# Slots by parts of 128 ranks, smaller routing groups, an attention in two halves and a staged first expert pair

### Which function is being tuned?

```python
xn = layernorm(x)                                  # 2048 tokens of 128
y = x + attn(xn) + ffn(xn)

# attn: two gated linear scans (fwd, bwd) over sequences of 256 tokens
xg = gelu(xn)
for d in (fwd, bwd):
    p = xg @ Wx + bx
    gate_x, gate_a = sigmoid(p @ Wgx + bgx), sigmoid(p @ Wga + bga)
    a = gate_a * sigmoid(a_logit)
    h_d = linear_scan(a, sqrt(1 - a*a) * (gate_x * p))
attn = gelu((h_f @ Wo_f + bo_f + h_b @ Wo_b + bo_b) / 2 + xn) @ ld_W + ld_b + xn

# ffn: 16 experts, top 2, capacity 320 tokens an expert
probs = sigmoid(xn @ gate_w.T); top_vals, sel = top_k(probs, 2)
weights = top_vals / (sum(top_vals) + 1e-6)
rank = cumsum(one_hot(sel)) at sel - 1             # in token order; over 320 is dropped
h = gelu(padded[e] @ w1[e]);  out[e] = h @ w2[e]   # 128 -> 256 -> 128
ffn = sum over k of weights * out[slot]
```

### What does the change do?

There are four routing groups (2, 2, 4 and 8 tiles), and x arrives in five loads instead of four. A slot's address is now part, expert, rank within the part: `slot_rows` has three parts of 16 x 128 rows, is emptied by three DMAs, and a scatter waits only for the parts that its tile can reach. The two experts of a token come from VectorE's `max` and `max_index`; normalising writes both copies of a row at once. Attention runs gates of chunks 0 and 1, their roots and scans, then the same of chunks 2 and 3. The first expert pair is loaded, transposed, multiplied and returned in stages of a tile.

```diff
-    GROUPS = [(0, 4), (4, 12), (12, 16)]
+    GROUPS = [(0, 2), (2, 4), (4, 8), (8, 16)]
+    LOADS = [(0, 2), (2, 4), (4, 8), (8, 12), (12, 16)]
...
-    NSLOT = E * CAP
+    PARTS = -(-CAP // P)
+    NSLOT = PARTS * E * P
...
@@ sync
+            load_x(0)
             sp.dma_start(wgate[:], w_gate).then_inc(s_wgate, 16)
+            load_x(2)
+            load_x(4)
             sp.wait_ge(s_empty, 2)
+            empty_slots(0)
+            empty_slots(1)
             sp.dma_start(watt[:], ...).then_inc(s_wts, 16)
             sp.dma_start(cols[:], cols_in).then_inc(s_wts, 16)
+            empty_slots(2)
...
+            def load_rows(it, r):
+                for g in range(SHARED):
+                    load_full(q, r, g, s_xe[r])
+                load_part(q, r, s_xe[r])
...
+            for g in range(SHARED):
+                sp.dma_start(xe[:, 0, g, :], by_expert[:, 0, g, :]).then_inc(s_xe_early[g], 16)
@@ gpsimd
-            pool.wait_ge(s_slots_empty, 16)
             for g, (start, end) in enumerate(GROUPS):
                 pool.wait_ge(s_slot, g + 1)
-                pool.wait_ge(s_rows2, end // TC)
                 for j in range(start, end):
+                    if j < PARTS:
+                        pool.wait_ge(s_slots_empty[j], 16)
...
+            pool.wait_ge(s_y_early, 1)
+            return_tile(0, 0)
+            pool.wait_ge(s_y_early, 2)
+            return_tile(0, 1)
+            pool.wait_ge(s_y, 3)
+            return_tile(0, 2)
@@ scalar
             gates(0)
...
+            gates(1)
             project(2)
-            gates(1)
+            load_table(ACT.Sqrt)
+            norms(0)
+            norms(1)
+            load_table(ACT.Sigmoid)
             project(3)
             gates(2)
             gates(3)
-            norms(0)
-            norms(1)
+            square(2)
+            square(3)
+            load_table(ACT.Sqrt)
             norms(2)
-            square(3)
             norms(3)
@@ vector, choose(g)
-                for k, src in enumerate((logit, logit2)):
-                    ... (best, hit, hit * keys, key, chosen, logit2: six steps a choice)
+                for j in range(js.start, js.stop):
+                    last = nc.vector.max(top[:, j, :], logit[:, j, :])
+                for j in range(js.start, js.stop):
+                    last = nc.vector.max_index(top_id[:, j, :], top[:, j, :], logit[:, j, :])
+                nc.vector.tensor_tensor(chosen[...], expert_id, top_id, ALU.is_equal)
                 nc.vector.tensor_tensor(mask[:, js, :], chosen[:, 0, js, :], chosen[:, 1, js, :],
                                         ALU.add).then_inc(s_mask, 1)
@@ vector, the attention
-                    if c < NC - 1:
+                    if c < NC // 2:
                         (norm = decay * decay)
...
+            scan(0)
+            scan(1)
             decays(2)
             decays(3)
+            scan(2)
+            scan(3)
@@ tensor, the first pair
+            early_transposes(0)
+            early_transposes(1)
             pe.wait_ge(s_g, NC)
+            for n in range(SHARED):
+                early_up(0, early_up_ps[n], slice(n * P, (n + 1) * P)).then_inc(s_up_early, 1)
+            early_transposes(2)
+            for n in range(SHARED):
+                pe.wait_ge(s_gelu_early, n + 1)
+                early_down(n, 0, n).then_inc(s_down_early, 1)
...
             with pe.Fori(1, NP // 2 - 1) as it:
                 up(it, 0)
                 up(it, 1)
+                down(it, 0)
                 transpose_rows(it, 1)
-                down(it, 0)
                 down(it, 1)
```

More of the change, by code:

```diff
@@ L51, in rglru_moe @@
     NP = E // 2
+    SHARED = CAP // P
+    EARLY = [(0, 1), (1, SHARED), (SHARED, PT)]
     EPS = 1e-5
@@ L130, in rglru_moe @@
         ps = ctx.enter_context(nc.psum_tensor("ps", [P, 8, 512], fp32))
-        s_x = [sem(f"s_x{c}") for c in range(NC)]
+        s_x = [sem(f"s_x{i}") for i in range(len(LOADS))]
         s_wts = sem("s_wts")
@@ L137, in rglru_moe @@
         s_empty = sem("s_empty")
-        s_slots_empty = sem("s_slots_empty")
+        s_slots_empty = [sem(f"s_slots_empty{i}") for i in range(PARTS)]
+        s_ldb = sem("s_ldb")
         s_zeroed = sem("s_zeroed")
@@ L147, in rglru_moe @@
         s_rstd = sem("s_rstd")
-        s_xn = [sem(f"s_xn{c}") for c in range(NC)]
-        s_xnt_ps = [sem(f"s_xnt_ps{c}") for c in range(NC)]
+        s_xn = [sem(f"s_xn{i}") for i in range(len(LOADS))]
+        s_xnt_ps = sem("s_xnt_ps")
         s_xnt = sem("s_xnt")
@@ L178, in rglru_moe @@
         s_xe = [sem(f"s_xe{r}") for r in range(2)]
-        s_xe_first = sem("s_xe_first")
-        s_xet_first_ps = sem("s_xet_first_ps")
+        s_xe_early = [sem(f"s_xe_early{i}") for i in range(3)]
+        s_xet_early_ps = sem("s_xet_early_ps")
+        s_xet_early = sem("s_xet_early")
+        s_up_early = sem("s_up_early")
+        s_gelu_early = sem("s_gelu_early")
+        s_down_early = sem("s_down_early")
+        s_full = sem("s_full")
+        s_y_early = sem("s_y_early")
         s_xet_ps = sem("s_xet_ps")
@@ L211, in rglru_moe, with xnt_bank @@
         OUT = [0, 1, 4, 5]
-        NORM = [2, 6]
+        NORM = [6, None, 2, 6]
+        IN = [6, 6, 2, 6]
+        def xnt_bank(i):
+            start, end = LOADS[i]
+            return ps[:, GATE[start // TC], start % TC * P:start % TC * P + (end - start) * P]
         def route_ps(g, part):
@@ L222, in rglru_moe, with result_ps, early_result_ps @@
         LD = [0, 1, 2, 3]
+        EARLY_T = [6, XE_T, XE_T + 1]
+        EARLY_UP = [4, 5]
+        EARLY_HALF = [2, 3]
+        EARLY_RES = {0: (7, 0), 1: (6, 0), 2: (6, 1), 3: (7, 1), 4: (7, 2)}
+        early_up_ps = [bank(b, FB * P).rearrange("p (b n) -> p b n", n=P) for b in EARLY_UP]
+        early_half_ps = [bank(b, FB * HALF).rearrange("p (b n) -> p b n", n=HALF) for b in EARLY_HALF]
+        def result_ps(tile):
+            b, n = (RES[0], tile) if tile < SHARED else (RES[1], tile - SHARED)
+            return ps[:, b, n * P:(n + 1) * P]
+        def early_result_ps(start, end):
+            b, n = EARLY_RES[start]
+            return ps[:, b, n * P:(n + end - start) * P]
         xet_ps = ps[:, XE_T:XE_T + 2, :].rearrange("p b n -> p (b n)")[:, 0:PT * P]
@@ L228, in _, with load_x, empty_slots @@
         def _(sp):
-            for c in (0, 2, 3):
-                sp.dma_start(x[:, c * TC:(c + 1) * TC, :], x_ap[:, c * TC:(c + 1) * TC, :]).then_inc(s_x[c], 16)
+            def load_x(i):
+                start, end = LOADS[i]
+                sp.dma_start(x[:, start:end, :], x_ap[:, start:end, :]).then_inc(s_x[i], 16)
+            def empty_slots(i):
+                sp.dma_start(slot_rows[i * E * P:(i + 1) * E * P, :].rearrange("(p a n) r -> p a (n r)", p=P, n=ER),
+                             empty_rows[:].rearrange("p n r -> p (n r)").unsqueeze(1).to_broadcast(
+                                 [P, E // ER, ER * ROW])).then_inc(s_slots_empty[i], 16)
@@ new lines, in _, with load_full, load_part @@
+            by_expert = slot_rows.rearrange("(g e p) r -> p e g r", g=PARTS, p=P)
+            def load_full(q, r, g, done):
+                sp.dma_start(xe[:, r, :, :].rearrange("p (e g) r -> p e g r", e=2)[:, :, g, :],
+                             by_expert[:, bass.ds(q * 2, 2), g, :]).then_inc(done, 16)
+            def load_part(q, r, done):
+                for o in range(2):
+                    sp.dma_start(xe[o * HALF:(o + 1) * HALF, r, SHARED, :],
+                                 by_expert[0:HALF, bass.ds(q * 2 + o, 1), SHARED, :].rearrange(
+                                     "p e r -> p (e r)")).then_inc(done, 16)
@@ L343, in _, with return_tile, return_pair @@
             pool.wait_ge(s_zeroed, 16)
-            with pool.Fori(0, NP // 2) as it:
-                for r in range(2):
[L346 to L354, removed]
+            def return_tile(r, n):
+                pool.indirect_dma_start(
+                    choice_rows, bass.IndirectOffsetOnAxis(tags[:, r, n:n + 1], 0),
+                    ye[:, r, n, :], None, bounds_check=last_id, oob_is_err=False).then_inc(s_back[r], 16)
+            def return_pair(it, r):
+                for n in range(PT):
+                    if n in (0, 2):
+                        pool.wait_ge(s_y, it * 4 + 2 * r + (3 if n == 0 else 4))
+                        pool.sem_inc(s_turn, 1)
+                    return_tile(r, n)
+            pool.wait_ge(s_tags, 1)
+            pool.wait_ge(s_y_early, 1)
[3 more added lines that the diff above has]
+            pool.wait_ge(s_y, 3)
+            pool.sem_inc(s_turn, 1)
+            return_tile(0, 2)
+            pool.wait_ge(s_y, 4)
+            pool.sem_inc(s_turn, 1)
+            for n in range(3, PT):
+                return_tile(0, n)
+            return_pair(0, 1)
+            with pool.Fori(1, NP // 2) as it:
+                for r in range(2):
+                    return_pair(it, r)
         @block.scalar
         def _(act):
```

(225 more changed lines are left out.)

296 lines of the change are left out of this document (130 added, 166 removed).

### What did one profiled run look like?

One profiled execution on the slowest core, in us unless ns is written; L12 is line 12 of the kernel. 1 busy time (PEld: TensorE's weight loads), 2 busy tenths in 40 slices (PEclk: granted clock), 3 DMA queues, 4 the chain that ended last, 5 costly groups with the idle time before them and its releaser, 6 DMA issues.

```text
span 137.7 us, 1965 instructions
## 1 busy us (share of the span) xinstructions
PE 117.7 (85%) x581; PEld 74.5 (54%) x581; DVE 76.1 (55%) x224; ACT 59.5 (43%) x104; POOL 75.4 (55%) x93
## 2 busy tenths in 40 slices
PE   0949899979989946664999999989969999999981
PEld 0237683533434311111688987969758777654570
DVE  4597766796899599982642633516061505110282
ACT  4037798976576945916123042140404294000031
POOL 6111137777777777830005877777777777780000
PEclk9999999999999999999599999999999999999999
DMA  3899994741211111117323827558464111112994
GB/s 111 245 397 289 321 413 159 163 164 60 62 50 46 58 48 48 58 37 185 103 94 108 255 80 253 193 158 250 139 193 135 48 57 43 36 45 60 343 360 155
DMA packets 17207, 20.73 MB, mean 151 GB/s; under 512 B 2318, under 2 KB 12688, under 8 KB 17200
## 3 DMA queue, kind: packets, MB, share of 16 engines
q1 hardware_dynamic: 9248, 10.41, 24.5%
q10 hardware_dynamic: 5648, 6.03, 14.0%
q0 software_dynamic: 2304, 4.21, 9.2%
HBM read 10.65 MB, written 10.52 MB: 154 GB/s over the span
## 4 chain that ended last, share of the span: by engine, by line
POOL 26%; issue 24%; DMA 17%; PE 17%; DVE 10%; POOLq 2%; ACTq 1%; ACT 0%; DVEq 0%; SPq 0%
POOL slot_rows L337 16%; POOL choice_rows L352 10%; PE ps L901 6%; DMA choice_rows<-ye,tags 6%; PE ps L913 6%; DMA back<-choice_rows 5%; DMA x<-x_d 3%; DMA xe<-slot_rows 2%; DMA slot_rows<-rows,slot 2%; PE ps L777 1%; DVE ye L713 1%; PE ps L787 1%; DVE stats L556 1%; PE ps L891 1%; DVE rows L568 1%
## 5 line engine op out<-in xcount | busy, mean ns | idle before, releaser
L352 POOL DMA_INDIRECT choice_rows<-ye,tags x40 | 39.1, 977 | 25.0 <-DVE ye L714 14.6
L337 POOL DMA_INDIRECT slot_rows<-rows,slot x32 | 31.5, 985 | 12.6 <-issue 12.6
L489 ACT ACTIVATE hid<-ps 128x640 f32<-128x640 f32 x16 | 11.3, 703 | 34.4 <-PE ps L901 34.4
L913 PE MATMUL ps<-w,hid 128*128 128x128 f32 x192 | 22.7, 275 | 0.0
L913 PEld LDWEIGHTS ps<-w,hid 128*128 128x128 f32 x192 | 22.1, 192 | 0.2 <-issue 0.2
L901 PE MATMUL ps<-xe_t,w 128*128 128x320 f32 x64 | 20.4, 465 | 2.0 <-DVE xe_t L703 1.1
L813 PE MATMUL ps<-ones 128*128 128x512 bf16 x50 | 14.5, 438 | 3.2 <-POOL ones L313 3.2
L901 PEld LDWEIGHTS ps<-xe_t,w 128*128 128x128 f32 x64 | 12.5, 206 | 6.9 <-issue 2.4
L806 PE MATMUL ps<-proj,watt 128*128 128x512 f32 x32 | 14.7, 603 | 1.2 <-DVE gate_x L655 1.1
L718 DVE COPY tags<-xe 128x5 int32<-128x5 int32 x8 | 1.5, 193 | 20.4 <-SPq L267 20.4
L806 PEld LDWEIGHTS ps<-proj,watt 128*128 128x128 f32 x32 | 5.5, 189 | 9.6 <-issue 7.0
(11 more groups left out here) (99 smaller groups left out, 167.5 us busy)
## 6 DMA issues: line engine op xcount, KB each, us to landing
w<-w_d ACTq DMA_DIRECT2D x16, 256.0 KB, 3.5
slot_rows<-empty_rows SPq DMA_DIRECT2D x1, 2580.0 KB, 13.8
xe<-slot_rows SPq DMA_DIRECT2D x7, 322.5 KB, 3.7
choice_rows<-zeros SPq DMA_DIRECT2D x1, 2048.0 KB, 15.1
back<-choice_rows SPq DMA_DIRECT2D x4, 256.0 KB, 5.4
back<-choice_rows ACTq DMA_DIRECT2D x4, 256.0 KB, 5.9
x<-x_d SPq DMA_DIRECT2D x3, 256.0 KB, 5.2
choice_rows<-ye,tags POOLq DMA_INDIRECT x40
```

What stands on the lines that cost most here:

```text
L337: pool.indirect_dma_start(slot_rows, bass.IndirectOffsetOnAxis(slot[:, k, j:j + 1], 0), rows[:, j, k, :], None, bounds_check=NSLOT - 1, oo ...
L352: pool.indirect_dma_start(choice_rows, bass.IndirectOffsetOnAxis(tags[:, r, n:n + 1], 0), ye[:, r, n, :], None, bounds_check=last_id, oob_ ...
L489: nc.scalar.activation(hid[:, o, :, o * HALF:o * HALF + CAP], ps[:, HID[o]:HID[o] + FB, 0:CAP], ACT.Gelu).then_inc(s_gelu, 1)
L913: last = mm(ps[:, RES[o], n * P:(n + 1) * P], hid[:, o, b, n * P:(n + 1) * P], w2[:, r, o, b, :], start=(b == 0), stop=(b == FB - 1))
```

### How long did it take before?

| what | us |
|---|---|
| time, median of 3 (137.61 to 139.69) | 138.37 |
| the profiled execution's own time | 139.54 |
| its span in the trace | 137.7 |
| first scatter starts / last scatter starts | 19.01 / 59.00 |
| first return starts / last return starts, ends | 73.08 / 123.10, 124.08 |
| busy: PE / DVE / POOL / ACT | 117.7 / 76.1 / 75.4 / 59.5 |

### What was predicted before the run?

GpSimd's row of indirect DMAs was taken to set the end: first return at about 65.5 us, 7.6 us earlier, then 40 returns without gaps and an unchanged tail of 13.6 us, giving 130.8 us, range 127 to 135.

### Did it help?

Run time went up by 4.0%.

The changed kernel takes 143.75 us (median of 4 runs, 143.05 to 145.94) beside 138.23 us: 1.0398 times the time before, interval 1.0317 to 1.0479. A second set of runs gave 142.41 us beside 139.05 us, 1.0244 times (1.0142 to 1.0347). The profiled execution took 143.05 us, its span is 141.2 us. Between the two profiled traces the spans differ by 3.5 us. Executions of one kernel differ by up to 2%, and the trace of before is of one of its longer ones (139.54 us), that of the change of its shortest, so the traces show less of the loss than the medians do.

What follows compares the result with a forecast made beforehand.

Steps and rivals of the forecast that it cites:

- GpSimd's row of returns sets the end: GpSimd's end: 32 scatters, one every 1.28 us, 40 returns at the same pace, then an unchanged tail of 13.6 us.
- First scatter at 13.5 us, last at 53.5: GpSimd's scatters: a smaller first group starts them at 13.5 us instead of 19.01; their rows land at about 56.
- An earlier start of the gates: Attention: gates start earlier, which with two squares fewer pays for about as much as the halves cost.
- two squares fewer: Attention: two squares fewer, with gates starting earlier, pay for about as much as the halves cost.
- VectorE idle "twice, some 3 us": Attention in halves: VectorE waits twice while roots are taken, some 3 us, besides two more table loads of 1.28 us.
- Last Gelu at about 62, first return 3.3 us behind it: Attention's end to first return: last Gelu at about 62 us, staged pair about 3.3 instead of 9.5, return at about 65.5.
- The returns without gaps: GpSimd's returns: after the first at about 65.5 us, 7.6 us earlier, they run without gaps.
- The way to no gain that was named: Attention: halves hold it until about 69 us, so the first return comes at 72 and the time is 137.
- slower: Whole kernel: the chance that the change makes it slower, put at 0.04, beside 0.10 for within 2%.

### Why was the prediction wrong?

**The main cause.** The first expert pair can't start before the attention is done, and the change ends the attention 8.25 us later: last scan at 69.86 instead of 61.61 us. Two parts of the change do it, in the two traces with 5.46 and 2.79 us. The first part is the attention in two halves, which stretch the way from the first gate product to the last scan from 31.85 to 37.31 us: with the old order of the attention alone put back, it is 32.69 us and the time falls from 143.75 us (142.41 in a second set of runs) to 138.46; put alone into the old kernel, the halves raise its time by 2.0%, 139.05 to 141.44 us. The second part is the head, the work ahead of the gates, which now lets TensorE fall to its lower clock (0.51 granted from 9 to 29 us, 1.00 before), so that the first gates come 2.79 us later: with 15 more idle-filling matmuls in the head and nothing else the time falls to 138.91 us. With the old order and these matmuls together the kernel takes 135.63 us, 1.8% less than before the change. Against the delay stands the staged first pair, which needs 5.8 instead of 11.5 us from the last scan to the first return.

**GpSimd's row of returns sets the end (right in its sum, not alone in it).** 40 returns take 51.0 us before and 52.3 after, and the tail 13.6 and 13.3. In all six traces of kernels with the staged pair the first return comes 5.78 or 5.79 us after the last scan, so what delays the attention delays the row. But in the changed kernel the chain that ended last runs through TensorE, whose products are done at 127.89 us, when the last return ends at 127.94; with the old order of the attention alone put back they are done 0.57 us behind it (123.28 against 122.71). That a shorter row of returns alone would gain little there follows from these two times, but wasn't tried.

**First scatter at 13.5 us, last at 53.5 (half right).** The first came at 12.33 us. The last came at 57.38, since the scatters caught up with their input: 1.3 us of extra wait for the last third of the empty rows and 4.0 for the last group's slots. It cost nothing, as the attention ended some 12 us behind it.

**"An earlier start of the gates" (wrong, the first failed step).** The prediction meant it to pay, with two squares fewer, for the table loads and waits of the halves; the gates started 2.79 us later. The change itself took the idle-filling matmuls in the head from 18 to 10, and the prediction gave that no price. In the trace the granted clock is half from about 9.5 to 29.4 us (mean of 9 to 29 us 0.51, 1.00 before), four projections take 3.76 us where eight took 3.90 before, and the next logits wait behind them. In the four traced kernels with 10 of these matmuls the first gate product starts at 31.26 to 33.62 us, in the two with 18 at 29.76 and 29.27, in the two with 25 at 28.52 and 29.21.

**VectorE idle "twice, some 3 us" as the cost of the halves (the second failed step).** The two waits are 1.24 and 3.50 us, 3.3 more than the one of 1.41 before, which was near. What was missed is TensorE's side: the last gates need banks, pieces of the memory that TensorE writes to, that VectorE frees only behind the first scans. So TensorE stands still for 4.98 us, its clock falls to half (0.50 granted from 51 to 57 us, 1.00 before the change), and eight gate matmuls take 6.51 instead of 3.60 us. That alone is worth 2.8 us in the trace: with 14 idle-filling matmuls in that gap and nothing else, the last gates take 3.67 us and the kernel 139.28 us. The two squares moved to ScalarE saved VectorE 0.7 us each, but ScalarE takes them in VectorE's second wait, with two others: 1.99 us of squares and 1.28 of table load stand there before the first root of the second half.

**Last Gelu at about 62, first return 3.3 us behind it (wrong by its start).** The Gelu ended at 71.77 and the first return came 3.88 us later. So the price of the staged pair was right within 0.6 us, and of the miss of 10.15 us at the first return (65.5 against 75.65) all but that came in with the attention.

**The returns without gaps (slightly wrong).** Three waits before early returns add 1.57 us.

**The way to no gain that was named (half right).** It was that the halves hold the attention until about 69 us, so that the first return comes at 72 and the time is 137. The attention's last Gelu did end that late, at 71.77, and the first return came at 75.65. But the halves were not alone in it: with them and 25 idle-filling matmuls in the head the last scan ended at 64.44, and with them in the old kernel at 65.28. The 137 us also left out 1.3 us of slower returns. The chance given to "slower" was 0.04.

**Open.** How much of the loss is the head and how much the halves depends on what else is in: the halves cost 3.3 us with 25 idle-filling matmuls in the head (138.91 against 135.63), 2.4 in the old kernel and 4 to 5.3 in the changed one. Nor is it shown that the number of idle-filling matmuls alone makes the head slow: 25 of them in the new order of the head undo it, 18 in that order weren't tried, and with the same 10 the first gate product moved by 2.4 us from trace to trace. The sum `x + rows`, which moved ahead of the first pair's evictions (2.27 us of VectorE), wasn't tried; the first Gelu of the pair started at 73.19, right behind its table at 73.08, so the trace gives it little.

### What carries over to other kernels?

When two chains meet at one point, add up both to that point before a gain on one is counted: in the old kernel the scattered rows were in at 63.9 us and the attention's last Gelu ended at 63.5, so a gain on the scatters alone could bring almost nothing. Before work of one engine is cut in two, write down what the engines on either side do in the gap: TensorE idle for 5 us paid twice, once in the wait and once in half-speed matmuls after it. Matmuls that compute nothing are part of the schedule, and a diff that drops them has to be priced like any other.

### What did the runs show of the hardware?

- The record of the granted clock can miss a slow stretch. In the changed kernel with the old attention order four projections took 3.53 us while the record of that stretch says 1.00; in the one with 25 idle-filling matmuls in the head the same four took 1.95 us, with the same 1.00. TensorE's timeline of the former, and then its row by stretch (columns as in the tables by stretch above):

```profile
18.93 3.53 PE L915 MATMUL ps<-xg_t,watt 128*128 128x512 f32 x4
```
```profile
18.00:22.00 4.00, 3.62 (x13) 1.95 (x14) 2.84 (x12) 2.96 (x7) 1.95 (x2) 1.00 0.53 211
```

  The Trainium skill, "TensorE: Matmul & The Clock Gate", section "Part 1: The HAM clock gate", warns that these events have been seen to be unreliable; this case agrees. Durations of equal matmuls are the safer reading.
- A change of ScalarE's table cost no more than the load itself: in the changed kernel the activation ahead of the first roots ended at 41.60 us, the load of their table ran from 41.62 to 42.90, and the next activation started at 42.91. The Trainium skill, "ScalarE: Activation LUTs", section "What ACT_TABLE_LOAD costs", gives 1283 ns for the load, which agrees, and about 1380 ns of drain on top, of which this trace shows nothing.
- VectorE's `max` and `max_index` come to 0.09 and 0.16 us a tile of 128 tokens with 16 logits each (in the changed kernel eight `max` took 0.71 us, and eight index searches with the loads of their values ran from 27.95 to 29.21 us).
